# A two-layer network in one launch: the small stages refolded, their loads split, and an early head for the delta stage

### Which function is being tuned?

```python
x = x + attn_a0(norm(x))   # decayed linear attention: state = 0.99*state + 0.01*v k^T, out = state q, then Wo and bo
x = x + ffn0(norm(x))      # mix with the row before: r = sigmoid(xr Wr^T), k = relu(xk Wk^T)^2, out = r * (k Wv^T)
                           #   xr = mu_r*x + (1 - mu_r)*x_prev, xk = mu_k*x + (1 - mu_k)*x_prev
x = x + attn_b0(norm(x))   # causal softmax attention, 16 heads of 64
x = x + ffn0(norm(x))
x = x + attn_a1(norm(x))   # delta rule, 16 heads, 256 features, then W_o and a second normalisation
x = x + ffn1(norm(x))      # x sign(W)^T
x = x + attn_b1(norm(x))   # rotary linear attention, gate, normalisation, Wo
x = x + ffn1(norm(x))
```

### What was edited?

- Attention: Wq and Wk are multiplied once into one matrix, so the scores come from one projection and the turned item itself; the term of bq is a 129th column of the value projection and is added with the mask's product. ScalarE normalises an item one step later, from a scale and an offset that GpSimd makes.
- Mixing: ScalarE writes the turned item twice, plain and scaled by 1 - mu_r; VectorE makes one mix, and the other becomes two matmuls with prepared weights. GpSimd adds to the residual. VectorE normalises one step later.
- Sign: the row mean is folded into the weight and the scale applied in the last addition; TensorE turns the residual itself; all steps are unrolled.
- Start: ten loads and six items of the input come first, the other 38 loads behind them; their weights are prepared after the attention stage, whose SyncE queue brings the other items.
- Softmax: one read of ScalarE stands ahead of a copy instead of behind it.
- Delta: the first four tiles of every lane group are loaded first and waited for alone.

```diff
+EARLY_TABLES = ("ident", "decay")
+HEAD = (4, 2)
+FIRST = {"turned": 1, "copied": 1, "folded": 2, "prepared": 2}
...
+        early = [(square[:, 0, :], w["L0_attn_a_Wk"]), (square[:, 1, :], w["L0_attn_a_Wq"]), (square[:, 2, :], w["L0_attn_a_Wo"]),
+                 (square[:, 7, :], w["L0_attn_a_Wv"]), (raw["bv"][:, :], w["L0_attn_a_bv"].unsqueeze(1)),
+                 (weight["a_bk"][:, :], w["L0_attn_a_bk"].unsqueeze(1)), (weight["a_bq"][:, :], w["L0_attn_a_bq"].unsqueeze(1)),
+                 (weight["a_bo"][:, :], w["L0_attn_a_bo"].partition_broadcast(P))]
+        early += [(const[key][:, :], cst[key]) for key in EARLY_TABLES]
...
+                for dst, src in early[0::2]:
                     sp.dma_start(dst, src).then_inc(loaded, 16)
-            for dst, src in x_loads[0::2]:
-                sp.dma_start(dst, src).then_inc(x_loaded, 16)
...
+            first = 0
+            for n, done in zip(HEAD, heads_in):
+                cols = slice(TB * first, TB * (first + n))
+                act.dma_start(residual[:, cols, :], x_tiles[:, cols, :]).then_inc(done, 16)
+                first += n
...
+            pe.wait_ge(loaded, 16 * len(early))
+            pe.transpose(ps[0][:, 0:P], square[:, 2, :], const["ident"][:, :]).then_inc(turned, 1)
+            pe.matmul(ps[1][:, 0:D], square[:, 0, :], square[:, 1, :], start=True, stop=True)
+            pe.matmul(ps[1][:, D:D + 1], square[:, 1, :], weight["a_bk"][:, :], start=True, stop=True)
+            pe.matmul(ps[1][:, D + 1:D + 2], square[:, 0, :], weight["a_bq"][:, :], start=True, stop=True)
...
+            pe.matmul(ps[1][:, D + 2:D + 3], bk_wide[:, :], weight["a_bq"][:, :], start=True, stop=True).then_inc(folded, 1)
...
+            pe.matmul(ps[0][:, P:2 * P], square[:, 7, :], weight["sq_a"][:, 2, :], start=True, stop=True)
+            pe.matmul(ps[0][:, 2 * P:3 * P], bv_wide[:, :], weight["sq_a"][:, 2, :], start=True, stop=True).then_inc(folded, 1)
...
+            dve.tensor_scalar(weight["mix_nu_r"][:, :], weight["mix_mu_r"][:, :], -1.0, 1.0, ALU.mult, ALU.add)
...
-def decayed_attention(nc, residual, const, weight):
+                                     in1=neg[:, :], op0=ALU.is_gt, op1=ALU.subtract).then_inc(prepared, 1)
...
+            dve.tensor_scalar(weight["sq_a"][:, 6, :], weight["sq_a"][:, 4, :], weight["mix_mu_k"][:, 0:1], None, ALU.mult).then_inc(prepared, 1)
...
+            dve.tensor_tensor(weight["sq_a"][:, 4, :], weight["sq_a"][:, 4, :], weight["sq_a"][:, 6, :], ALU.subtract)
...
+            dve.tensor_copy(weight["rot_qkvg"][:, 3 * D:4 * D], ps_fold[:, 0:D])
+            dve.tensor_tensor(weight["sign"][:, :], weight["sign"][:, :], ps_fold[:, P:2 * P], ALU.subtract)
...
+def decayed_attention(nc, x, residual, const, weight, heads_in):
...
+            head = sum(HEAD)
+            for u in range(2):
+                sp.dma_start(tiles(residual, head + u), item(head + u)).then_inc(x_in[u], 16)
+            with sp.Fori(0, (B - head) // 2 - 1) as i:
+                for u in range(2):
...
+                    sp.dma_start(tiles(residual, 2 * i + (head + 2 + u)), item(2 * i + (head + 2 + u))).then_inc(x_in[u], 16)
...
+                    pool.tensor_scalar(spread[:, :], mv[u][:, :, 1], LN_EPS, None, ALU.add).then_inc(rstd_done, 1)
+                    pool.tensor_scalar(opposite[:, :], mv[u][:, :, 0], -1.0, None, ALU.mult).then_inc(rstd_done, 1)
...
+                    pool.tensor_tensor(rstd[u][:, :], spread[:, :], const["neg_half"][:, 0:TB], ALU.pow).then_inc(rstd_done, 1)
...
+                    pool.tensor_tensor(offset[u][:, :], opposite[:, :], rstd[u][:, :], ALU.mult).then_inc(offset_done, 1)
...
                 if live(3):
...
-                    dve.tensor_tensor(sm[1 - u][:, :, :], ps_s[:, 0:3 * P].rearrange("p (c t) -> p c t", c=3),
-                                      const["decay"][:, :].rearrange("p (c t) -> p c t", c=3), ALU.mult).then_inc(sm_ready, 1)
...
+                    for j, cols in ((0, slice(0, S)), (1, slice(S, 3 * P))):
+                        dve.scalar_tensor_tensor(out=sm[1 - u][:, :, :].rearrange("p c t -> p (c t)")[:, cols], in0=ps_s[:, cols], scalar=vo[1 - u][:, j, D:C],
+                                                 in1=const["decay"][:, cols], op0=ALU.add, op1=ALU.mult).then_inc(sm_ready, 1)
                 if live(2):
...
-                    dve.tensor_tensor(vo[u][:, :, :], ps_v[:, 0:S].rearrange("p (j d) -> p j d", j=TB),
-                                      weight["a_bov"][:, :].unsqueeze(1).broadcast_to([P, TB, D]), ALU.add).then_inc(v_ready, 1)
-                if live(0):
...
-                    ln_apply(dve, xn[u], tiles(residual, s), mv, rstd, xn_ready)
+                    dve.tensor_tensor(vo[u][:, :, :], ps_v[:, 0:TB * C].rearrange("p (j d) -> p j d", j=TB),
+                                      weight["a_bov"][:, :].unsqueeze(1).broadcast_to([P, TB, C]), ALU.add).then_inc(v_ready, 1)
...
+                if live(1):
+                    x = tiles(residual, s - 1)
+                    act.wait_ge(offset_done, count(s - 1))
...
+                    for j in range(TB):
+                        act.activation(xn[1 - u][:, j, :], x[:, j, :], ACT.Identity, bias=offset[1 - u][:, j:j + 1],
+                                       scale=rstd[1 - u][:, j:j + 1]).then_inc(xn_ready, 1)
+                if live(2):
...
-                    act.activation(qT[u][:, :], ps_qk[:, 0:S], ACT.Identity, bias=weight["a_bq"][:, 0:1]).then_inc(qk_ready, 1)
-                    act.activation(kT[u][:, :], ps_qk[:, S:2 * S], ACT.Identity, bias=weight["a_bk"][:, 0:1]).then_inc(qk_ready, 1)
+                    act.activation(kT[u][:, :], ps_k[:, 0:S], ACT.Identity, bias=weight["a_bqk"][:, 0:1]).then_inc(k_ready, 1)
                 if live(1):
...
                     act.copy(xT[1 - u][:, :], ps_x[:, 0:S]).then_inc(xt_ready, 1)
...
-                    pe.matmul(ps_s[:, 0:S], kT[1 - u][:, 0:P], qT[1 - u][:, :], start=True, stop=True)
-                    pe.matmul(ps_s[:, S:S + P], kT[1 - u][:, P:S], qT[1 - u][:, P:S], start=True, stop=True).then_inc(s_done, 1)
...
+                    pe.matmul(ps_s[:, 0:S], kT[1 - u][:, 0:P], xT[1 - u][:, :], start=True, stop=True)
+                    pe.matmul(ps_s[:, S:S + P], kT[1 - u][:, P:S], xT[1 - u][:, P:S], start=True, stop=True).then_inc(s_done, 1)
...
-                    pe.matmul(ps_qk[:, 0:S], wq, xT[u][:, :], start=True, stop=True)
-                    pe.matmul(ps_qk[:, S:2 * S], wk, xT[u][:, :], start=True, stop=True).then_inc(qk_done, 1)
...
 def channel_mix(nc, tag, residual, const, weight, store=None):
...
+                if live(4):
+                    x = tiles(residual, s - 4)
...
+                    pool.tensor_tensor(x, x, gated[u][:, :, :], ALU.add).then_inc(added, 1)
...
+            def step(s, u, live):
+                if live(1):
...
+                    ln_apply(dve, xn[1 - u], tiles(residual, s - 1), mv[1 - u], rstd[1 - u], xn_ready)
                 if live(0):
-                    ln_stats(dve, tiles(residual, s), stats, mv, ln_done, s)
-                if live(1):
...
-                    dve.tensor_tensor(dx[:, :], xT[1 - u][:, 1:1 + S], xT[1 - u][:, 0:S], ALU.subtract).then_inc(dx_ready, 1)
+                    ln_stats(dve, tiles(residual, s), stats, mv[u], ln_done, s)
                 if live(4):
-                    x = tiles(residual, s - 4)
...
-                    dve.tensor_tensor(gated[:, :, :], gate[u][:, :].rearrange("p (j d) -> p j d", j=TB),
-                                      ps_o[u][:, 0:S].rearrange("p (j d) -> p j d", j=TB), ALU.mult).then_inc(added, 1)
-                if live(1):
...
+                    dve.tensor_tensor(gated[u][:, :, :], gate[u][:, :].rearrange("p (j d) -> p j d", j=TB),
+                                      ps_o[u][:, 0:S].rearrange("p (j d) -> p j d", j=TB), ALU.mult).then_inc(gated_ready, 1)
+                if live(1):
+                    dve.wait_ge(xs_ready, count(s - 1))
...
-                    for out, mu in ((xr, "mix_mu_r"), (xk, "mix_mu_k")):
-                        dve.scalar_tensor_tensor(out=out[1 - u][:, :], in0=dx[:, :], scalar=weight[mu][:, 0:1],
-                                                 in1=xT[1 - u][:, 0:S], op0=ALU.mult, op1=ALU.add).then_inc(mixed, 1)
-                if live(4):
...
-                    dve.tensor_tensor(x, x, gated[:, :, :], ALU.add).then_inc(added, 1)
-                if live(0):
...
-                    ln_apply(dve, xn[u], tiles(residual, s), mv, rstd, xn_ready)
+                    dve.scalar_tensor_tensor(out=xr[1 - u][:, :], in0=xT[1 - u][:, 1:1 + S], scalar=weight["mix_mu_r"][:, 0:1],
+                                             in1=xs[1 - u][:, 0:S], op0=ALU.mult, op1=ALU.add).then_inc(mixed, 1)
...
+                if live(1):
...
+                    act.copy(xT[1 - u][:, 1:1 + S], ps_x[1 - u][:, 0:S])
```

(110 more changed lines are left out.)

322 lines of the change are left out of this document (185 added, 137 removed).

### What did one profiled run look like?

The page is one execution under the profiler, slowest core; times in us unless marked ns, Lnnn a source line. Parts: engine busy times, 40 slices in busy tenths (PEclk is TensorE's granted clock), DMA queues, the critical chain, the costliest instruction groups (busy, mean ns, idle before and its releaser), DMA issues. The chain is left out here.

```text
span 4352.8 us, 156200 instructions
## 1 busy us (share of the span) xinstructions
PE 3647.0 (84%) x55151; PEld 2629.1 (60%) x55151; DVE 3195.5 (73%) x11829; ACT 2312.2 (53%) x6822; POOL 1662.3 (38%) x2412
## 2 busy tenths in 40 slices
PE   5759999999999956889898899988888876777776
PEld 4636666666666644666666666666666654444544
DVE  5855555555555574999999999999999995555556
ACT  1336666666666634666666666666666641233331
POOL 1216666666666731122222222222222223333333
PEclk9979999999999997999999999999999986889986
DMA  4000000000000003212222212222212211000001
GB/s 102 0 0 1 1 0 0 0 0 0 0 0 0 1 28 59 41 36 44 46 43 42 46 34 45 45 43 42 46 36 42 45 39 51 2 0 0 0 0 39
DMA packets 347775, 108.94 MB, mean 25 GB/s; under 512 B 291256, under 2 KB 335824, under 8 KB 347216
## 3 DMA queue, kind: packets, MB, share of 16 engines
q1 hardware_dynamic: 339232, 97.35, 10.9%
q10 hardware_dynamic: 7984, 4.00, 0.4%
HBM read 54.09 MB, written 47.19 MB: 23 GB/s over the span
## 5 line engine op out<-in xcount | busy, mean ns | idle before, releaser
L628 POOL TENSOR_SCALAR soft_probs<-soft_probs,soft_inv 128x128 f32<-128x128 f32 (+1 forms) x1024 | 763.3, 763 | 408.5 <-DVE soft_inv L670 408.5
L1286 ACT COPY delta_featT<-delta_ps_f 128x512 f32<-128x512 f32 x1024 | 580.5, 617 | 401.0 <-PE delta_ps_f L1401 400.4
L726 ACT ACTIVATE soft_probs<-soft_probs,soft_neg_max 128x128 f32<-128x128 f32 (+1 forms) x1024 | 452.3, 444 | 358.6 <-DVE soft_neg_max L686 358.6
L664 DVE COPY soft_probsT<-soft_ps_t 128x768 f32<-128x768 f32 x256 | 245.1, 958 | 496.3 <-PE soft_ps_t L804 496.3
L1401 PE MATMUL delta_ps_f<-const_ident,delta_feat_k 128*128 128x128 f32 x2048 | 426.1, 290 | 113.7 <-issue 64.2
L1125 DVE SCALAR_TENSOR_TENSOR delta_feat_q<-delta_y_q 128x256 f32<-128x256 f32 x1024 | 493.0, 481 | 26.9 <-ACT delta_y_k L1312 24.2
L1132 DVE TENSOR_TENSOR delta_feat_k<-delta_y_k 128x256 f32<-128x256 f32 x1024 | 426.5, 417 | 0.0
L1401 PE MATMUL delta_ps_f<-const_ident,delta_feat_q 128*128 128x128 f32 x2048 | 396.4, 275 | 4.8 <-issue 4.8
L1386 PE MATMUL delta_ps_j<-w_delta_qkvb,delta_hT 128*128 128x512 f32 x768 | 388.4, 614 | 0.5 <-ACT delta_hT L1303 0.5
L1224 DVE TENSOR_TENSOR delta_products<-delta_solved,delta_coeff 128x31 f32<-128x31 f32 (+15 forms) x992 | 379.6, 383 | 5.4
L1222 DVE TENSOR_TENSOR delta_solved<-delta_solved,delta_products 128x31 f32<-128x31 f32 (+15 forms) x992 | 363.4, 366 | 21.6 <-issue 13.1
(11 more groups left out here) (261 smaller groups left out, 8189.3 us busy)
## 6 DMA issues: line engine op xcount, KB each, us to landing
delta_lanes<-scratch_gram SPq DMA_DIRECT2D x64, 272.0 KB, 3.8
scratch_solved<-delta_solved SPq DMA_DIRECT2D x64, 256.0 KB, 3.2
delta_inverse<-scratch_solved SPq DMA_DIRECT2D x256, 64.0 KB, 2.3
scratch_gram<-delta_gram SPq DMA_DIRECT2D x128, 68.0 KB
scratch_gram<-delta_gram SPq DMA_DIRECT2D x256, 34.0 KB, 2.1
scratch_before<-residual SPq DMA_DIRECT2D x32, 128.0 KB, 1.8
residual<-scratch_before SPq DMA_DIRECT2D x8, 512.0 KB, 10.6
scratch_after<-residual SPq DMA_DIRECT2D x256, 16.0 KB, 1.5
```

The lines of the kernel that those rows point to most:

```text
L628: pool.tensor_scalar(probs[w][:, i, cols], probs[w][:, i, cols], inv[w][:, i, j:j + 1], None, ALU.mult).then_inc(probs_ready, 1)
L726: mm = act.activation(probs[w][:, i, cols], probs[w][:, i, cols], ACT.Exp, scale=-1.0, bias=neg_max[w][:, i, j:j + 1], accum_out=sums[w][: ...
L1286: act.copy(featT[i][:, :, :].rearrange("p n (c s) -> p c n s", c=2)[:, :, :, 0:L], ps_f[i][:, :].rearrange("p (c n s) -> p c n s", c=2, s= ...
```

### How long did it take before?

| | before |
|---|---|
| time, median of 3 runs | 4355.89 us (4354.19 to 4356.24) |
| time of the profiled execution | 4354.6 us |
| its span | 4352.8 us |
| busy: TensorE, VectorE, ScalarE, GpSimd | 84%, 73%, 53%, 38% |

### Did it help?

The edit saved 3.2% of the run time.

The changed kernel takes 4217.3 us (median of 4 runs, 4214.5 to 4220.4) against 4355.8 us: a ratio of 0.9684, 95% interval 0.9672 to 0.9696. The profiled execution has a span of 4218.5 us, 134.3 us less than before.

| stretch | before, us | after, us | difference | forecast |
|---|---|---|---|---|
| start, up to the first statistics | 51.4 | 37.2 | -14.2 | -24 with the next row |
| attention, after it the late preparation | 106.9 | 100.5 + 6.4 | 0.0 | |
| mixing 1 | 118.8 | 102.5 | -16.3 | -30 |
| softmax | 1258.4 | 1234.2 | -24.2 | -8 |
| mixing 2, with the wait for delta's rows | 144.5 | 107.9 | -36.6 | -30 and -20 |

The account below looks back on a forecast made before the run. Work touched outside softmax, delta and rotary was taken as short stages in sequence, so each loss leaves the end: start 24, mixing 60, sign 40, delta 20, softmax 8, together 152 of 4355.9 us, giving 4204 us, range 4160 to 4244.

Parts of the forecast that it names:

- Sign stages: Both sign stages: two normalising operations go and TensorE stops waiting for its own item's copy; 20 us each, 40 together.
- Mixing: Both mixing stages: difference, one mix and the addition leave VectorE; 0.95 us over 64 items, 60 us off.
- the two loops that would rule: Mixing stages: normalise, turn, two ScalarE copies, mix; or the statistics and GpSimd's power; about 2.6 us an item.
- Softmax: Softmax stage: ScalarE's read of projections moves ahead of a copy, TensorE waits for it at times; perhaps 8 us off.
- The danger named as the strongest way to be slower: Softmax: moved read holds the copy back in 192 of 256 groups, and TensorE; 182 us back, 4386 us; slower 0.02.
- Start: Kernel start through attention: ten small loads first, attention begins at 27 us, lighter attention, later preparation; sum 24 us off.
- the later preparation: Weights prepared after the attention stage, copied by ScalarE: 9 us come back.
- Delta's head: Delta stage's first wait: 256 KB instead of 4 MB ahead, about 5 us stay; 20 us off.

### Why was the prediction right, and where its sum was not?

Main cause. The change made the kernel 138.5 us faster (134.3 us by the spans of the profiled executions) because stages that follow one another without overlap each lost a wait or some VectorE work: 43.1 us in the two sign stages, 34.6 us in the two mixing stages, 24.2 us in softmax, 18.3 us at the head of the delta stage and 14.2 us at the start. The largest of them, the sign stages, is chiefly an order of TensorE's instructions: with that order alone put into the old kernel the two stages fell from 76.2 and 76.3 us to 61.2 and 59.3 us (the kernel from 4355 to 4321.9 us), and with the old order put back into the new kernel they took 72.8 and 73.0 us (the kernel 4254.7 us).

Sign stages, said to lose 40 us through two normalising operations less on VectorE and an end to TensorE's wait for the copy of the item that it has just turned (transposed): right in size, at 43.1 us, and the wait had the larger share. The lighter VectorE took about 3.4 us a stage while the old order stood (76.2 to 72.8 us) and 4.7 to 6.4 us once the order was new (59.3 to 54.6 us, 61.2 to 54.8 us).

The period was put at 1.55 us with TensorE still at 0.50 of its clock; it came out at 1.63 us, (3573.37 - 3570.12)/2 between VectorE's statistics, and the clock did not stay: it rose to 0.90 and 0.94 over the stages. That the clock would stay low was wrong, but it cost the forecast nothing. In the first items of the stage, still at 0.50, the period was 1.60 and 1.64 us already; TensorE's six matmuls of an item followed one another there in 1.28 us, less than the period. Only where VectorE had its old work did the clock give something: with the order alone put into the old kernel, the period fell from 2.22 to 1.94 us at 0.50 and then to 1.72 us at the higher level. With the operations of the new kernel and the order alone exchanged the clock was 0.50 throughout, so here its level goes with how TensorE's work is strung and not with its amount. The Trainium skill ("TensorE: Matmul & The Clock Gate", Part 1) has the clock at either 1.2 or 2.4 GHz; the rows agree in that each of the two transposes of an item took 421 ns at the lower level and 273 ns where the clock was high. What holds the 1.63 us was not isolated.

Mixing, said to lose 60 us because VectorE gives up the difference of neighbouring rows, one of two mixes and the addition to the residual: measured 34.6. This term was mis-sized. VectorE's removed work was counted rightly (2.1 us an item were to stay; 75.7 us for 32 items are 2.37 us, 0.27 us of it the stretching told next), and the two loops that would rule were named, but the period came out at 2.95 us and not 2.6 us, which over 64 items is 22 of the 25 us missed. The addition was taken from VectorE as if GpSimd did it for nothing. GpSimd's addition of 728 ns coincides with VectorE's normalising and stretches it from 340 to 473 ns on the mean, (473 - 340) x 2 = 0.27 us an item, in the middle of both loops. Put back on VectorE it made the kernel faster, 4200.6 us against 4217.3, with the normalising at 342 ns again.

The two loops, one through TensorE's transposes, ScalarE's two copies and the mix, the other through the statistics and GpSimd's power (the inverse standard deviation), ruled in turn: steps of 2.75 and 3.15 us alternated, and the longer one ended in a wait of 0.35 us for the power. Putting the statistics ahead of the normalising took the wait for the power away (12.5 to 0.7 us over both stages) but laid the statistics into the other loop: the same work in that order took 4242.9 us, with VectorE waiting about 1.1 us an item for ScalarE's second copy.

The Trainium skill ("SBUF — State Buffer", "SBUF: two separate sides") says that VectorE and GpSimd share a pair of ports under an exclusive lock: when a VectorE operation that uses the pair meets a GpSimd operation, the one that starts first holds the pair for its whole instruction and the other blocks. The trace agrees: in every pair that met an addition, 56 of the 64, the first normalising operation ended only 0.08 to 0.09 us after the addition. The pair got longer by less than the rest of the addition (0.39 us where 0.66 us were still to run), because the first operation would have run 0.34 us of them anyway: 0.66 + 0.08 = 0.74 us is what it took.

Softmax, said to lose 8 us because TensorE's projections wait for ScalarE's read at times: the mechanism was right, the size a third of the 24.2 us measured. With the read put back alone the kernel took 4241.8 us, 24.5 us more. This term was mis-sized: TensorE's waits for that read stood in the trace before, 41.7 us in a stretch of 1200 us, and weren't read out. They fell to 8.5 us in one of 1150 us, and about three quarters of that difference left the stage's time, as TensorE is busy 1175 of its 1258 us. The danger named as the strongest way to be slower, the copy behind the moved read held back and TensorE with it, didn't show: TensorE's other waits were 23.9 us in the stretch before and 23.0 us in the one after.

Start, said to lose 24 us together with the lighter attention stage and the preparation moved behind it: measured 14.2. The term that missed is the attention stage's beginning, put at 27 us and measured at 37.2. The estimate divided the late loads alone by 216 GB/s and left out the first loads and the head of the input, about 1.4 MB. It also had the late loads too small, at 5.8 MB: of the 11.1 MB that the kernel before loaded, 4.2 MB were input and 0.6 MB what now comes first, which leaves 6.3 MB. And it took the bytes as the only limit, while the last twenty loads are limited by one engine issuing them. Issued by two engines, they let the stage begin at 30.0 us. The rest nearly held: attention lost 6.4 us (forecast 9) and the later preparation cost 6.4 us (forecast 9), so these two cancelled as forecast. A likely reason for the smaller gain, not shown by a run, is that the masked product in two parts takes 0.73 us where it took 0.55 us, and TensorE waits some 0.2 us for it.

Delta's head, said to lose 20 us because 256 KB instead of 4 MB lie ahead of VectorE's first rows: 18.3 us, with 7.1 us of waiting left instead of 5. The items behind it didn't suffer, 1957.5 us against 1957.8.

The time ended 13 us above the forecast of 4204 us and inside its range. That it came so close is in part luck: two misses of 25 and 10 us towards less gain met one of 16 us towards more and one of 3 us in the sign stages.

### What carries over to other kernels?

When VectorE's work is moved to GpSimd, look for what VectorE will be doing at that moment: if the two meet in a loop, the freed time can come back as a longer instruction, and the old place may be the better one. In a stage of few and short matmuls write down, for each in-order engine, which item its next instruction needs; an order in which a product follows its own item's turn and copy cost 15 to 18 us in a stage of 73 to 76, more than the work that was saved on VectorE. Where an engine is busy over nine tenths of a stage, read its few waits one by one before sizing a change of order: they are what such a change can give back.

### What did the runs show of the hardware that was not expected?

TensorE's granted clock stayed at 0.50 through a whole sign stage whose matmuls were busy for 53 of 76 us, and an exchange of two groups of instructions on TensorE alone brought it to 0.77 and 0.93 in the old kernel and from 0.50 to 0.90 and 0.94 in the new one. The same 192 matmuls were busy 53.1 us in one order and 31.7 us in the other. Busy time is not stage time, though: where the period could be read at both levels, the clock was worth 0.22 us of 1.94 us an item in the old kernel with the new order, and nothing that shows in the new kernel (1.60 and 1.64 us in the first items at 0.50, 1.63 us later at 1.00).

VectorE's 128x128 normalising operation took 333 ns at least and 755 ns at most in the second mixing stage, and 342 ns on the mean once GpSimd had no addition to run beside it. The hindrance shows as no wait in the trace, but as a longer instruction, which ended 0.08 to 0.09 us after GpSimd's addition every time that the two met.
